# Accumulating scatters into one row per token, in a decoder layer with a two-choice mixture of experts

## The chip, the cores and the metric

The kernel runs on one core of a Trainium2 chip. The metric is device time in microseconds (us) for one execution; the times before are 431.61 us as the median of 3 runs (431.43 to 432.9). The profiled execution, from which all rows below come, took 433.23 us, with a span of 431.5 us from its first to its last instruction.

## The reference, cut to what matters

A decoder layer on x of shape (16, 128, 256): linear attention, cross attention, and a mixture of experts, each followed by a residual sum and a layer norm. Only the last part is touched:

```python
g = gelu(xt @ wg1 + bg1); probs = softmax(g @ wg2)      # 2048 tokens, 8 experts
top_vals, top_idx = top_k(probs, 2)                      # two choices per token
h = gelu(einsum('nd,edh->enh', xt, w_in))                # 256 -> 512
o = einsum('enh,ehd->end', h, w_out)                     # 512 -> 256
y = einsum('ne,end->nd', gates, o)                       # gates: top_vals at top_idx, else 0
x = layernorm(x + y)
```

The kernel gives each of a token's two copies half of the residual: a token's row is the sum of its two choices' rows, each already holding its share.

## The kernel before, in words

Five engines run programs of their own and meet at semaphores; the order of work on each engine is written out by hand. Tokens are scattered (line 497) into one bucket of DRAM rows per expert, `bkt`. Then the experts run over 24 tiles of bucket rows: tiles 0 to 14 (`BIG` = 15) hold 256 rows in two halves, tiles 15 to 23 (`SMALL` = 9) hold 128 rows in one half. `halves(t)` says which. The tables that say where a tile starts and whose expert it uses (`base`, `texp`, `down_f`) are worked out on VectorE in three parts: for the first `FULL` = 3 tiles, for the other large tiles, and for the small ones (`small_tiles`, placed behind `gated(3)`; the third increment of `s_tables`, line 930).

For a tile t: SyncE loads its rows (`tile_load`, line 399, up to `NX` = 7 tiles ahead); TensorE turns them (`tile_turn`, line 1286), multiplies up (`up`, 24 matmuls, line 326) and down (`down`, 24 matmuls in a large tile, 12 in a small one, line 1321), and in the middle of `down(t)` reads the expert of tile t+2; ScalarE takes two GELU copies (line 754); VectorE forms the low parts (`tile_low`, line 972; `hidden_low`, line 1150), finds each row's gate and home (`whose`, lines 979 to 983) and the gated result (`gated`, line 1158, one instruction a half, into `Y[t % 2]`); GpSimd writes each half by an indirect DMA, one DRAM row of 1 KB per partition (`put`, line 566). TensorE's order for its step t is `tile_turn(t+2)`, `up(t+1)`, `down(t)`; VectorE's is `tile_low(t+2)`, `hidden_low(t+1)`, `whose(t+2)`, `gated(t)`. `gated(t)` waits until `put(t-2)` has landed, because it writes the same buffer.

The DRAM array `parts` has a spare row for every row of every tile (rows without a token go there), then 2048 rows for the first choices and 2048 for the second. The last stage waits for all puts, loads both arrays (`PT[0]` on SyncE's queue, line 422, `PT[1]` on ScalarE's, line 769; 8 pieces of 256 KB each), adds them (even groups on VectorE, line 1193; odd groups on GpSimd, line 574), takes each row's mean and variance (lines 1197 to 1202), a power on GpSimd (line 581), a shift (line 1186), the normalised row on ScalarE (line 775), and stores (line 427).

Of the kernel before, what the change touches and what calls it, by code (L numbers as in the profile page):

```python
# [26 lines left out]
f32 = mybir.dt.float32  # L27
# [3 lines left out]
ALU = mybir.AluOpType  # L31
# [5 lines left out]
P = 128  # L37
# [5 lines left out]
GT = 2  # L43
# [14 lines left out]
RB, RG, RI = D, D + 2, D + 4  # L58
SPARE = MAXT * TW

# [9 lines left out]
def decoder_layer(nc, x, ctx, wpack, rows, vecs, wg1, bg1, wg2, w_in, w_out, out):  # L70
    bkt = nc.dram_tensor("bkt", (NE * CAP + TW, RW), f32).ap()
    parts = nc.dram_tensor("parts", (SPARE + 2 * NB * S, D), f32).ap()
    es = ExitStack()
    with es:  # L74
# [6 lines left out]
        def sem(name):  # L81
# [135 lines left out]
        EW_v = EW[:].rearrange("q e l (p n) -> q e l p n", p=2)  # L217
        PT = [EW[:, 2 * k:2 * k + 2, :, :].rearrange("q e l n -> q (e l n)").bitcast(f32)
              .rearrange("q (b d) -> q b d", b=NB) for k in range(2)]
        EWF = [scratch[:, 2048 + 1024 * p:3072 + 1024 * p] for p in range(2)]  # L220
# [61 lines left out]
        s_scat = [sem(f"s_scat{g}") for g in range(NG)]  # L282
        s_pad, s_padded = sem("s_pad"), sem("s_padded")
        s_tld = [sem(f"s_tld{k}") for k in range(NX)]
        s_tT, s_tTh, s_tTl = sem("s_tT"), sem("s_tTh"), sem("s_tTl")
# [7 lines left out]
        s_fy, s_outs = sem("s_fy"), sem("s_outs")  # L293
        s_fadd, s_fnm = sem("s_fadd"), sem("s_fnm")

# [10 lines left out]
        def halves(t):  # L306

            return HALVES if t < BIG else 1

        def upto(t):  # L310

            return HALVES * min(t, BIG) + max(t - BIG, 0)

        def put_of(r, f):

            return len(range(r, MAXT if f == 0 else BIG, 2))

# [31 lines left out]
        def _(sp):  # L349
# [27 lines left out]
            def emit(step, b, p, half):  # L377
# [4 lines left out]
                if step == "weights" and b >= 2:  # L382
                    if b >= 4:
                        sp.wait_ge(s_ewl, b - 3)
                    else:
# [4 lines left out]
                     "load/0 weights/0", emit, "load:15 weights:15 weights:16 weights:17")  # L390

            def tile_load(t):
                if t >= NX:
                    sp.wait_ge(s_y, upto(t - NX + 1))
                if t == BIG:
                    sp.wait_ge(s_tables, 3)
                n = halves(t)
                first = sp.value_load(base[0:1, t:t + 1], min_val=0, max_val=NE * CAP)
                sp.dma_start(TX[t % NX][:, 0:n, :], rows_of(bass.ds(first, n * P), n)).then_inc(s_tld[t % NX], 16)
# [18 lines left out]
            for f in range(HALVES):  # L418
                for r in range(2):
                    sp.wait_ge(s_put[r][f], 16 * put_of(r, f))  # L420
            for g in range(NB // GT):
                sp.dma_start(PT[0][:, GT * g:GT * g + GT, :],
                             parts[SPARE:SPARE + NB * S].rearrange("(s b) d -> s b d", b=NB)[:, GT * g:GT * g + GT, :])\
                  .then_inc(s_yld[g], 16)
            for g in range(NB // GT):
# [7 lines left out]
        def _(pool):  # L433
# [35 lines left out]
            pool.iota(along_i[:], [[1, 32]], base=0, channel_multiplier=0).then_inc(s_cst, 1)  # L469
            pool.iota(ids_i[:], [[P, NB], [NB * S, 2]], base=SPARE, channel_multiplier=1).then_inc(s_cst, 1)  # L470
            pool.iota(spare_i[:], [[TW, MAXT], [P, HALVES]], base=0, channel_multiplier=1).then_inc(s_cst, 1)
            pool.wait_ge(s_cst, 18)
# [87 lines left out]
            def put(t):  # L560

                pool.wait_ge(s_home, t + 1)
                for f in range(halves(t)):
                    pool.wait_ge(s_y, upto(t) + f + 1)
                    pool.nop(nofuse=True)
                    pool.indirect_dma_start(parts, bass.IndirectOffsetOnAxis(ap=home[:, t, f:f + 1], axis=0),  # L566
                                            Y[t % 2][:, f, :], None).then_inc(s_put[t % 2][f], 16)
            for t in range(MAXT):
                put(t)

            def sum_of_choices(g):
                rows = slice(GT * g, GT * g + GT)
                pool.wait_ge(s_yld[g], 32)
                pool.tensor_tensor(rows_all[:, rows, :], PT[0][:, rows, :], PT[1][:, rows, :], ALU.add).then_inc(s_fadd, 1)

            for g in range(NB // GT):
                rows = slice(GT * g, GT * g + GT)
                if g % 2 == 0:
                    sum_of_choices(g + 1)
                pool.wait_ge(s_fve, g + 1)  # L580
                pool.tensor_tensor(frs[:, rows], fve[:, rows], neghalf[:, 0:GT], ALU.pow).then_inc(s_frs, 1)
# [3 lines left out]
        def _(act):  # L585
# [179 lines left out]
            for f in range(HALVES):  # L765
                for r in range(2):
                    act.wait_ge(s_put[r][f], 16 * put_of(r, f))
            for g in range(NB // GT):
                act.dma_start(PT[1][:, GT * g:GT * g + GT, :],
                              parts[SPARE + NB * S:SPARE + 2 * NB * S].rearrange("(s b) d -> s b d", b=NB)[:, GT * g:GT * g + GT, :])\  # L770
                   .then_inc(s_yld[g], 16)
            for b in range(NB):
# [7 lines left out]
        def _(dve):  # L780
# [128 lines left out]
            def tables(lo, hi):  # L909

                n = hi - lo
                hit = passed[:, lo:hi, :] if lo else passed0[:]
                small(dve.tensor_tensor(end[:], start[:], ntile[:], ALU.add))
                small(dve.tensor_tensor(hit[:, :, 0:NE], end[:].unsqueeze(1).to_broadcast([P, n, NE]),
                                        along[:, lo:hi].unsqueeze(2).to_broadcast([P, n, NE]), ALU.is_le))
                small(dve.tensor_reduce(texp_f[:, lo:hi], hit[:, :, 0:NE], AX.X, ALU.add))
                small(dve.tensor_scalar(down_f[:, lo:hi], texp_f[:, lo:hi], -1.0, float(NE), ALU.mult, ALU.add))
                small(dve.tensor_scalar(texp[:, lo:hi], texp_f[:, lo:hi], float(NE - 1), None, ALU.min))
                rows = halves(lo) * P
                small(dve.scalar_tensor_tensor(origin[:, 0:NE], start[:], -float(rows), ecap[:], ALU.mult, ALU.add))  # L920
                if lo:
                    small(dve.scalar_tensor_tensor(origin[:, 0:NE], used[:], float(TW), origin[:, 0:NE], ALU.mult, ALU.add))
                small(dve.tensor_tensor(hit, along[:, 0:NE + 1].unsqueeze(1).to_broadcast([P, n, NE + 1]),
                                        texp_f[:, lo:hi].unsqueeze(2).to_broadcast([P, n, NE + 1]), ALU.is_equal))
                small(dve.tensor_tensor(hit, hit,
                                        origin[:].unsqueeze(1).to_broadcast([P, n, NE + 1]), ALU.mult))
                small(dve.tensor_reduce(base_f[:, lo:hi], hit, AX.X, ALU.add))
                small(dve.scalar_tensor_tensor(base_f[:, lo:hi], along[:, lo:hi], float(rows), base_f[:, lo:hi],
                                               ALU.mult, ALU.add))
                dve.tensor_scalar(base[:, lo:hi], base_f[:, lo:hi], float(NE * CAP), None, ALU.min).then_inc(s_tables, 1)  # L930
# [44 lines left out]
            def whose(t):  # L975

                n = halves(t)
                rows = TX[t % NX][:, 0:n, :]
                small(dve.tensor_scalar(mine[:, 0:n, :], rows[:, :, RB:RB + 2], down_f[:, t:t + 1], None, ALU.is_equal))
                small(dve.tensor_tensor(picked[:, :, 0:n, :], rows[:, :, RG:RG + 4].rearrange("p f (v k) -> p v f k", v=2),  # L980
                                        mine[:, 0:n, :].unsqueeze(1).to_broadcast([P, 2, n, 2]), ALU.mult))
                small(dve.tensor_reduce(gate[:, t, :, 0:n], picked[:, :, 0:n, :], AX.X, ALU.add))
                dve.tensor_tensor(home[:, t, 0:n], gate[:, t, 1, 0:n], spare_f[:, t, 0:n], ALU.max).then_inc(s_home, 1)
# [169 lines left out]
            def gated(t):  # L1153
                dve.wait_ge(s_dn, t + 1)
                for f in range(halves(t)):
                    if t >= 2:
                        dve.wait_ge(s_put[t % 2][f], 16 * (t // 2))
                    dve.scalar_tensor_tensor(Y[t % 2][:, f, :], bank[4 + t % 2][:, f * D:(f + 1) * D],  # L1158
# [30 lines left out]
            for g in range(NB // GT):  # L1189
                rows = slice(GT * g, GT * g + GT)  # L1190
                if g % 2 == 0:
                    dve.wait_ge(s_yld[g], 32)
                    small(dve.tensor_tensor(rows_all[:, rows, :], PT[0][:, rows, :], PT[1][:, rows, :], ALU.add))  # L1193
                else:
                    dve.wait_ge(s_fadd, g // 2 + 1)
                for b in range(GT * g, GT * g + GT):
# [12 lines left out]
        def _(pe):  # L1209
# [80 lines left out]
            def expert_of(t):  # L1290
                if t in (FULL, BIG):
                    pe.wait_ge(s_tables, 2 + (t == BIG))
                return pe.value_load(texp[0:1, t:t + 1], min_val=0, max_val=NE - 1)

# [343 lines left out]
```

## Time and profile before

| what | us |
|---|---|
| runs: median (lowest to highest of 3) | 431.61 (431.43 to 432.9) |
| profiled execution: its time, and its span | 433.23, 431.5 |
| busy in the span: TensorE, VectorE, ScalarE, GpSimd | 356.6, 307.0, 224.7, 219.7 |

Times are counted from the start of the span. "Busy" is an average over stages that have different limits, and a matmul's end is modelled; so the argument is made stage by stage: the tiles, from about 290 us to 405.84 us, and the last stage, from there to the end. A row of the view by stretches gives the stretch, its length, for TensorE's matmuls, its weight loads, VectorE, ScalarE and GpSimd the busy time with the count of instructions, then the clock granted to TensorE as a share of its full speed, the busy share of the 16 DMA engines, and the GB/s that they moved. A row of a timeline gives start, duration, engine, line, what was written from what, and in brackets the idle time ahead of it with what ended it; a row for several instructions has their count behind an x. A few matmul records can be missing.

### The profile page before, as it was taken

The page shows a single profiled execution, that of the slowest core. Times are in us where ns is not written, and L with a number is a line of the kernel's source. Part 1 is how long each engine was busy: PE and PEld are TensorE (multiplying, and loading weights), DVE is VectorE, ACT ScalarE, POOL GpSimd, SP SyncE. Part 2 cuts the span into 40 slices and gives each one's busy share as a digit, 9 for nine tenths or more (in the row PEclk, how much of TensorE's full clock was granted, in tenths as well). Part 3 has the DMA queues.
Part 4 walks back from the last instruction along what each step waited for, and adds up shares of the span by engine and source line. Part 5 has one row for each costly group of instructions (what it writes and reads, how often), then busy time and mean ns, then how long its engine had stood idle before and what let it go on. Part 6 is the DMA issues. An engine that isn't in the chain of part 4 may idle for free. (4 is left out here: it accounts for less than half of the span.)

```text
span 431.5 us, 12382 instructions
## 1 busy us (share of the span) xinstructions
PE 356.6 (83%) x4040; PEld 285.7 (66%) x4040; DVE 307.0 (71%) x890; ACT 224.7 (52%) x528; POOL 219.7 (51%) x286
## 2 busy tenths in 40 slices
PE   2968999999999999999798676769999999989200
PEld 1656787777877777777676454548889999867100
DVE  3876888888888888888668874685776665644193
ACT  3434666667666666667747354523644444333034
POOL 8344457576566756576437882445133333422273
PEclk9998999999999999999979885789999999999755
DMA  7520012220122202221012333256223222310393
GB/s 227 184 61 26 6 70 75 74 76 19 58 75 77 75 2 74 77 75 50 2 51 69 107 115 100 86 172 182 91 70 89 87 76 75 100 50 26 125 374 124
DMA packets 21228, 38.35 MB, mean 89 GB/s; under 512 B 3536, under 2 KB 10960, under 8 KB 21168
## 3 DMA queue, kind: packets, MB, share of 16 engines
q1 hardware_dynamic: 16608, 26.05, 19.2%
q0 software_dynamic: 3408, 9.41, 6.0%
q10 hardware_dynamic: 1152, 2.10, 1.3%
q8 instruction: 37, 0.61, 0.6%
q14 instruction: 23, 0.19, 0.2%
HBM read 24.70 MB, written 12.84 MB: 87 GB/s over the span
## 5 line engine op out<-in xcount | busy, mean ns | idle before, releaser
L566 POOL DMA_INDIRECT parts<-QKT,rows_all x39 | 37.8, 968 | 80.4 <-DVE QKT L1158 75.0
L326 PE MATMUL bank<-QS,EW 128*128 128x256 f16 (+1 forms) x384 | 62.1, 263 | 6.5 <-DVE XB L972 6.5
L482 POOL TENSOR_TENSOR rstd<-veps,neghalf 128x1 f32<-128x1 f32 x48 | 37.9, 789 | 38.2 <-DVE veps L834 38.0
L1150 DVE TENSOR_TENSOR R<-scratch,QV 128x512 f16<-128x512 f32 x39 | 26.8, 691 | 41.1 <-ACT scratch L754 33.2
L1321 PE MATMUL bank<-EW,QV 128*128 x312 | 49.1, 274 | 3.5 <-issue 3.0
L326 PE MATMUL bank<-XB,EW 128*128 128x256 f16 (+1 forms) x192 | 48.7, 261 | 0.0
L754 ACT ACTIVATE scratch<-bank 128x512 f32<-128x512 f32 x39 | 23.4, 600 | 46.3 <-PE bank L326 46.3
L326 PEld LDWEIGHTS bank<-QS,EW 128*128 x384 | 37.5, 100 | 13.0 <-issue 7.3
L497 POOL DMA_INDIRECT bkt<-REC,dest x32 | 33.9, 1060 | 21.3 <-DVE REC L876 13.1
L1077 DVE TENSOR_REDUCE NM<-bank 128x4 bf16<-128x512 f32 x64 | 39.6, 678 | 1.5 <-PE bank L1473 1.4
L689 ACT ACTIVATE rows_all<-bank 128x512 f32<-128x512 f32 x64 | 33.2, 603 | 9.4 <-PE bank L1507 9.4
L1321 PEld LDWEIGHTS bank<-EW,QV 128*128 128x128 f16 x312 | 29.8, 98 | 11.9 <-issue 7.3
L326 PE MATMUL bank<-XCTh,weights 128*128 128x128 f16 x256 | 27.9, 225 | 7.7 <-ACT rows_all L689 7.7
L326 PE MATMUL bank<-weights,XCTh 128*128 128x512 f16 (+1 forms) x128 | 31.8, 338 | 2.1 <-DVE XCTl L989 2.1
L1321 PE MATMUL bank<-EW,R 128*128 x156 | 32.7, 273 | 0.0
L326 PEld LDWEIGHTS bank<-XCTh,weights 128*128 128x128 f16 x256 | 21.4, 101 | 10.5 <-ACT rows_all L689 9.9
L604 ACT ACTIVATE QS<-bank 128x512 f16<-128x512 f32 (+1 forms) x24 | 12.5, 520 | 29.6 <-PE bank L1286 29.6
L511 POOL TENSOR_TENSOR QE<-QE,qrec 128x256 f32<-128x256 f32 x16 | 9.9, 621 | 30.8 <-DVE qrec L1033 30.8
L326 PE MATMUL bank<-XCTl,weights 128*128 128x128 f16 x128 | 24.0, 224 | 0.0
L754 ACT ACTIVATE QV<-bank 128x512 f16<-128x512 f32 x39 | 23.4, 601 | 0.0
L326 PE MATMUL bank<-weights,XCTl 128*128 128x512 f16 (+1 forms) x64 | 21.7, 338 | 0.0
L1229 PE MATMUL bank<-weights,NT 128*128 128x256 f32 x64 | 19.2, 427 | 2.6 <-DVE NT L1104 2.6
(234 smaller groups left out, 954.0 us busy)
## 6 DMA issues: line engine op xcount, KB each, us to landing
scratch<-w_in SPq DMA_DIRECT2D x8, 512.0 KB, 3.3
scratch<-w_out SPq DMA_DIRECT2D x8, 512.0 KB, 3.3
rows_all<-bkt SPq DMA_DIRECT2D x15, 262.0 KB, 3.0
XC<-x SPq DMA_DIRECT2D x16, 128.0 KB, 3.2
XC<-ctx SPq DMA_DIRECT2D x16, 128.0 KB, 3.1
EW<-parts SPq DMA_DIRECT2D x8, 256.0 KB, 6.9
EW<-parts ACTq DMA_DIRECT2D x8, 256.0 KB, 8.0
out<-rows_all SPq DMA_DIRECT2D x8, 256.0 KB, 2.1
```

Source lines behind the costliest of these rows:

```text
L326: last = pe.matmul(dst, a(c), b(c), start=(c == 0 and i == 0), stop=(c == n - 1 and i == 2))
L482: pool.tensor_tensor(rstd[n][p][:], veps[n][p][:], neghalf[:, 0:1], ALU.pow).then_inc(s_rs[n], 1)
L497: pool.indirect_dma_start(bkt, bass.IndirectOffsetOnAxis(ap=dest[:, k, b:b + 1], axis=0), REC[:, b, :], None)\
L511: pool.tensor_tensor(QE[p][:].rearrange("p (h d) -> p h d", h=NH), QE[p][:].rearrange("p (h d) -> p h d", h=NH), qrec[p][:].unsqueeze(2).t ...
L566: pool.indirect_dma_start(parts, bass.IndirectOffsetOnAxis(ap=home[:, t, f:f + 1], axis=0), Y[t % 2][:, f, :], None).then_inc(s_put[t % 2] ...
L604: act.activation(dst, src, ACT.Copy, scale=scale).then_inc(signal, 1)
L689: act.activation(EX[p][:, u, :, :], chunks(bank[SC_BANK[u]], 4), ACT.Exp, scale=DH ** -0.5)\
L754: act.activation(dst[t % 2][:, hc * g:hc * g + hc, 0:n * P], chunks(bank[2 * (t % 2) + g], hc, n * P), ACT.Gelu, scale=2.0 / WSCALE).then_ ...
L1077: dve.tensor_reduce(NM[p][:, u, 0:4], chunks(bank[NAT_BANK[u]], 4), AX.X, ALU.max, negate=True).then_inc(s_mx, 1)
L1150: dve.tensor_tensor(HL[t % 2][:, part, 0:n * P], HF[t % 2][:, part, 0:n * P], HH[t % 2][:, part, 0:n * P], ALU.subtract).then_inc(s_hl, 1)
L1229: last = pe.matmul(dst, a(c), b(c), start=(c == 0), stop=(c == KC - 1))
L1321: last = pe.matmul(bank[4 + t % 2][:, f * D:(f + 1) * D], a[t % 2][:, h, f * P:(f + 1) * P], b[:, h, :], start=(h == 0 and i == 0 and f == 0),
```

## The change

Each half of a tile is now added to the DRAM rows instead of written to them: a token has one row, and both choices go to it. So `parts` has 2048 rows and 256 spare ones, shared by all tiles. They are cleared beforehand by two DMAs from a blank tile, and a put waits until both halves of the tile before it have landed. The tiles come in another order: six large ones, then nine pairs of a large and a small one. `slot(t)` gives a tile's place in the tables. The last stage loads one array straight into `rows_all` (even groups on SyncE's queue, odd ones on ScalarE's), and the sums on VectorE and GpSimd are gone. The core of the diff:

```diff
-SPARE = MAXT * TW
+SPARE = TW
+ORDER = "B" * (BIG - SMALL) + "BS" * SMALL
-    parts = nc.dram_tensor("parts", (SPARE + 2 * NB * S, D), f32).ap()
+    parts = nc.dram_tensor("parts", (SPARE + NB * S, D), f32).ap()
...
         def halves(t):
-            return HALVES if t < BIG else 1
+            return HALVES if ORDER[t] == "B" else 1
+        def slot(t):
+            return ORDER[:t].count(ORDER[t]) + BIG * (ORDER[t] == "S")
...
             # SyncE, behind the last weight load
+            sp.dma_start(parts[SPARE:SPARE + NB * S].rearrange("(s b) d -> s b d", b=NB),
+                         blank[:, 0:D].unsqueeze(1).to_broadcast([P, NB, D])).then_inc(s_cleared, 16)
+            sp.dma_start(parts[0:SPARE].rearrange("(s b) d -> s b d", b=HALVES),
+                         blank[:, 0:D].unsqueeze(1).to_broadcast([P, HALVES, D])).then_inc(s_cleared, 16)
             def tile_load(t):
                 if t >= NX:
                     sp.wait_ge(s_y, upto(t - NX + 1))
-                if t == BIG:
+                if slot(t) == BIG:
                     sp.wait_ge(s_tables, 3)
...
-            for g in range(NB // GT):
-                sp.dma_start(PT[0][:, GT * g:GT * g + GT, :], ...
+            for g in range(0, NB // GT, 2):
+                sp.dma_start(rows_all[:, GT * g:GT * g + GT, :],
+                             parts[SPARE:].rearrange("(s b) d -> s b d", b=NB)[:, GT * g:GT * g + GT, :]).then_inc(s_yld[g], 16)
...
             def put(t):
                 pool.wait_ge(s_home, t + 1)
+                if t == 0:
+                    pool.wait_ge(s_cleared, 32)
+                for f in range(halves(t - 1) if t else 0):
+                    pool.wait_ge(s_put[(t - 1) % 2][f], 16 * put_of((t - 1) % 2, f, t))
                 for f in range(halves(t)):
                     pool.wait_ge(s_y, upto(t) + f + 1)
                     pool.nop(nofuse=True)
                     pool.indirect_dma_start(parts, bass.IndirectOffsetOnAxis(ap=home[:, t, f:f + 1], axis=0),
-                                            Y[t % 2][:, f, :], None).then_inc(s_put[t % 2][f], 16)
+                                            Y[t % 2][:, f, :], None, compute_op=ALU.add).then_inc(s_put[t % 2][f], 16)
...
             for g in range(NB // GT):
-                if g % 2 == 0:
-                    sum_of_choices(g + 1)
                 pool.wait_ge(s_fve, g + 1)
                 pool.tensor_tensor(frs[:, rows], fve[:, rows], neghalf[:, 0:GT], ALU.pow).then_inc(s_frs, 1)
...
             for g in range(NB // GT):
-                if g % 2 == 0:
-                    dve.wait_ge(s_yld[g], 32)
-                    small(dve.tensor_tensor(rows_all[:, rows, :], PT[0][:, rows, :], PT[1][:, rows, :], ALU.add))
-                else:
-                    dve.wait_ge(s_fadd, g // 2 + 1)
+                dve.wait_ge(s_yld[g], 16)
...
             def expert_of(t):
-                if t in (FULL, BIG):
-                    pe.wait_ge(s_tables, 2 + (t == BIG))
-                return pe.value_load(texp[0:1, t:t + 1], min_val=0, max_val=NE - 1)
+                if slot(t) in (FULL, BIG):
+                    pe.wait_ge(s_tables, 2 + (slot(t) == BIG))
+                return pe.value_load(texp[0:1, slot(t):slot(t) + 1], min_val=0, max_val=NE - 1)
```

The other changed lines count halves in the new order (`upto`, `put_of`), use `slot(t)` where the tables are read, and set the bases of the row numbers.

## Rows read from the trace of the kernel before

**Rows 1.** Busy time of each engine in stretches: tile steps, and the last stage.
```profile
319.45:353.51 34.06, 34.06 (x315) 30.80 (x314) 20.42 (x55) 15.97 (x30) 11.78 (x13) 1.00 0.31 95
368.82:371.77 2.95, 2.95 (x40) 2.64 (x39) 1.39 (x5) 1.47 (x3) 1.55 (x3) 1.00 0.41 122
371.77:375.88 4.11, 3.73 (x40) 2.82 (x39) 2.71 (x9) 1.47 (x3) 1.67 (x2) 1.00 0.38 116
375.88:392.48 16.60, 14.86 (x154) 11.46 (x153) 8.21 (x30) 5.88 (x12) 3.83 (x4) 1.00 0.15 51
409.62:424.60 14.98, 0.00 (x0) 0.00 (x0) 14.56 (x51) 6.55 (x12) 11.19 (x11) 0.50 0.85 314
```

**Rows 2.** Timeline of TensorE: six matmuls inside the up of a small tile.
```profile
373.22 0.35 PE L326 MATMUL bank<-QS,EW 128*128 128x128 f16 x2
373.47 0.35 PE L326 MATMUL bank<-QS,EW 128*128 128x128 f16 x2
```

**Rows 3.** Timeline of TensorE: the start of step 5, and the last matmuls.
```profile
313.37 0.60 PE L1286 MATMUL bank<-ident,rows_all 128*128 128x128 f32 x4
314.20 0.28 PE L326 MATMUL bank<-QS,EW 128*128 128x256 f16 x1 [0.23 <-DVE XB L972]
...
400.62 0.41 PE L1321 MATMUL bank<-EW,QV 128*128 x2 [0.39 <-DVE R L1150]
401.84 0.27 PE L1321 MATMUL bank<-EW,R 128*128 x1
```

**Rows 4.** Timeline of VectorE and SyncE's queue: the small tiles' table; a load.
```profile
313.29 0.17 DVE L930 TENSOR_SCALAR base<-base_f 128x9 int32<-128x9 f32 x1
326.20 0.87 DVE L1158 SCALAR_TENSOR_TENSOR QKT<-bank,rows_all 128x256 f32<-128x256 f32 x2
327.81 0.34 SPq L399 DMA_DIRECT2D rows_all<-bkt  x1
```

**Rows 5.** Timeline of GpSimd: the puts of a large tile, and the last put.
```profile
327.43 0.96 POOL L566 DMA_INDIRECT parts<-QKT,rows_all  x1 [3.45 <-DVE QKT L1158]
328.69 0.96 POOL L566 DMA_INDIRECT parts<-QKT,rows_all  x1 [0.30 <-issue]
...
403.38 0.96 POOL L566 DMA_INDIRECT parts<-QKT,rows_all  x1 [0.81 <-issue]
```

**Rows 6.** DMA issues (count, KB, median us to landing) and GpSimd's queue (packets, MB).
```profile
parts<-QKT,rows_all POOLq DMA_INDIRECT x39, 2.9
parts<-QKT,rows_all POOLq DMA_INDIRECT x1, 2.4
rows_all<-bkt SPq DMA_DIRECT2D x9, 131.0 KB, 2.2
q0 software_dynamic: 3408, 9.41, 6.0%
```

**Rows 7.** SyncE's queue before the tiles: last weight load, and a wait.
```profile
246.06 0.33 SPq L387 DMA_DIRECT2D scratch<-w_out  x1
...
SPq L404 <- DMA bkt<-REC,dest: 14.1, 1, 14.1
```

**Rows 8.** Timeline of the last stage: first loads, then VectorE.
```profile
405.84 3.78 SPq L422 DMA_DIRECT2D EW<-parts  x8
409.62 0.69 DVE L1193 TENSOR_TENSOR rows_all<-EW 128x512 f32<-128x512 f32 x1 [6.98 <-DMA EW<-parts]
412.26 0.75 DVE L1197 BATCH_NORM_STATS2 fst<-rows_all 128x6 f32<-128x256 f32 x2
413.41 0.69 DVE L1193 TENSOR_TENSOR rows_all<-EW 128x512 f32<-128x512 f32 x1
417.29 0.69 DVE L1193 TENSOR_TENSOR rows_all<-EW 128x512 f32<-128x512 f32 x1
```

**Rows 9.** TensorE after a long wait, and the stretch behind it.
```profile
288.22 0.28 PE L326 MATMUL bank<-QS,EW 128*128 128x256 f16 x1 [3.53 <-DVE XB L972]
...
290.00:292.00 2.00, 2.00 (x11) 1.40 (x10) 0.80 (x3) 0.00 (x0) 0.83 (x1) 0.50 0.61 155
```

More of the change, by code:

```diff
@@ L217, in decoder_layer @@
         EW_v = EW[:].rearrange("q e l (p n) -> q e l p n", p=2)
-        PT = [EW[:, 2 * k:2 * k + 2, :, :].rearrange("q e l n -> q (e l n)").bitcast(f32)
-              .rearrange("q (b d) -> q b d", b=NB) for k in range(2)]
         EWF = [scratch[:, 2048 + 1024 * p:3072 + 1024 * p] for p in range(2)]
@@ L283, in decoder_layer @@
         s_pad, s_padded = sem("s_pad"), sem("s_padded")
+        s_cleared = sem("s_cleared")
         s_tld = [sem(f"s_tld{k}") for k in range(NX)]
@@ L293, in decoder_layer @@
         s_fy, s_outs = sem("s_fy"), sem("s_outs")
-        s_fadd, s_fnm = sem("s_fadd"), sem("s_fnm")
+        s_fnm = sem("s_fnm")
         B_XC, B_QV, B_KK, B_QK, B_ST, B_O, B_S0, B_AO, B_X1, B_KV = 4, 0, 7, 0, 1, 3, 4, 6, 3, 2
@@ L306, in halves, with put_of @@
         def halves(t):
-            return HALVES if t < BIG else 1
+            return HALVES if ORDER[t] == "B" else 1
+        def slot(t):
+            return ORDER[:t].count(ORDER[t]) + BIG * (ORDER[t] == "S")
         def upto(t):
-            return HALVES * min(t, BIG) + max(t - BIG, 0)
-        def put_of(r, f):
-            return len(range(r, MAXT if f == 0 else BIG, 2))
+            return sum(halves(i) for i in range(t))
+        def put_of(r, f, end=MAXT):
+            return sum(halves(i) > f for i in range(r, end, 2))
         def past(row, back):
@@ L394, in tile_load @@
                     sp.wait_ge(s_y, upto(t - NX + 1))
-                if t == BIG:
+                if slot(t) == BIG:
                     sp.wait_ge(s_tables, 3)
                 n = halves(t)
-                first = sp.value_load(base[0:1, t:t + 1], min_val=0, max_val=NE * CAP)
+                first = sp.value_load(base[0:1, slot(t):slot(t) + 1], min_val=0, max_val=NE * CAP)
                 sp.dma_start(TX[t % NX][:, 0:n, :], rows_of(bass.ds(first, n * P), n)).then_inc(s_tld[t % NX], 16)
@@ L420, in _ @@
                     sp.wait_ge(s_put[r][f], 16 * put_of(r, f))
-            for g in range(NB // GT):
-                sp.dma_start(PT[0][:, GT * g:GT * g + GT, :],
-                             parts[SPARE:SPARE + NB * S].rearrange("(s b) d -> s b d", b=NB)[:, GT * g:GT * g + GT, :])\
-                  .then_inc(s_yld[g], 16)
+            for g in range(0, NB // GT, 2):
+                sp.dma_start(rows_all[:, GT * g:GT * g + GT, :],
+                             parts[SPARE:].rearrange("(s b) d -> s b d", b=NB)[:, GT * g:GT * g + GT, :]).then_inc(s_yld[g], 16)
             for g in range(NB // GT):
@@ L469, in _ @@
             pool.iota(along_i[:], [[1, 32]], base=0, channel_multiplier=0).then_inc(s_cst, 1)
-            pool.iota(ids_i[:], [[P, NB], [NB * S, 2]], base=SPARE, channel_multiplier=1).then_inc(s_cst, 1)
-            pool.iota(spare_i[:], [[TW, MAXT], [P, HALVES]], base=0, channel_multiplier=1).then_inc(s_cst, 1)
+            pool.iota(ids_i[:], [[P, NB], [0, 2]], base=SPARE, channel_multiplier=1).then_inc(s_cst, 1)
+            pool.iota(spare_i[:], [[0, MAXT], [P, HALVES]], base=0, channel_multiplier=1).then_inc(s_cst, 1)
             pool.wait_ge(s_cst, 18)
@@ L566, in put @@
                     pool.indirect_dma_start(parts, bass.IndirectOffsetOnAxis(ap=home[:, t, f:f + 1], axis=0),
-                                            Y[t % 2][:, f, :], None).then_inc(s_put[t % 2][f], 16)
+                                            Y[t % 2][:, f, :], None, compute_op=ALU.add).then_inc(s_put[t % 2][f], 16)
             for t in range(MAXT):
                 put(t)
[L571 to L574, printed above, removed]
             for g in range(NB // GT):
                 rows = slice(GT * g, GT * g + GT)
-                if g % 2 == 0:
-                    sum_of_choices(g + 1)
                 pool.wait_ge(s_fve, g + 1)
@@ L767, in _ @@
                     act.wait_ge(s_put[r][f], 16 * put_of(r, f))
[L768 to L771, printed above, removed]
+            for g in range(1, NB // GT, 2):
+                act.dma_start(rows_all[:, GT * g:GT * g + GT, :],
+                              parts[SPARE:].rearrange("(s b) d -> s b d", b=NB)[:, GT * g:GT * g + GT, :]).then_inc(s_yld[g], 16)
             for b in range(NB):
@@ L918, in tables @@
                 small(dve.tensor_scalar(texp[:, lo:hi], texp_f[:, lo:hi], float(NE - 1), None, ALU.min))
-                rows = halves(lo) * P
+                rows = TW if lo < BIG else P
                 small(dve.scalar_tensor_tensor(origin[:, 0:NE], start[:], -float(rows), ecap[:], ALU.mult, ALU.add))
@@ L978, in whose @@
                 rows = TX[t % NX][:, 0:n, :]
-                small(dve.tensor_scalar(mine[:, 0:n, :], rows[:, :, RB:RB + 2], down_f[:, t:t + 1], None, ALU.is_equal))
+                small(dve.tensor_scalar(mine[:, 0:n, :], rows[:, :, RB:RB + 2], down_f[:, slot(t):slot(t) + 1], None, ALU.is_equal))
                 small(dve.tensor_tensor(picked[:, :, 0:n, :], rows[:, :, RG:RG + 4].rearrange("p f (v k) -> p v f k", v=2),
@@ L1156, in gated @@
                     if t >= 2:
-                        dve.wait_ge(s_put[t % 2][f], 16 * (t // 2))
+                        dve.wait_ge(s_put[t % 2][f], 16 * put_of(t % 2, f, t))
                     dve.scalar_tensor_tensor(Y[t % 2][:, f, :], bank[4 + t % 2][:, f * D:(f + 1) * D],
```

## The prediction

> **What bounds the kernel now.** I read the stretches of the tile loop first, then TensorE's timeline inside them, then GpSimd's puts and their landings, and last the timeline of the end. Everything ahead of the tiles is only touched by the two clears.
>
> In the large tiles TensorE is the bound: six steps took 34.06 us with no idle time, 5.68 each [rows 1]. In the small ones it is not the array. One small step ran in 2.95 us; the next took 4.11, and the four after it 16.60, so 4.15 each, for the same 38 matmuls [rows 1]. In such a step three matmuls come 0.25 us apart, 83 ns each [rows 2]; I read this as TensorE being fed too slowly: instructions arrive at one pair of weight load and matmul every 83 ns, plus the stop in which the expert's number is read. Large tiles are worked off more slowly than they arrive, so a reserve piles up, and the first small steps live on it. The puts bound nothing: a tile's result waits for no put here. At the end VectorE is the bound: from 409.62 to 424.60 it is busy for 14.56 of 14.98 us [rows 1].
>
> The sum is made against the profiled execution; it took 433.23 us, 1.6 above the median of the runs, and I carry the difference over to 431.6.
>
> **The order of the tiles.** The code gives a large step 52 matmuls, 14 more than a small one. At 83 ns these add 1.16 to the 4.15 us that a small step takes to arrive [rows 1, 2], so a large one arrives in 5.31 us and is worked off in 5.68. Today this 0.37 is lost, since the reserve is full. In a pair it helps the small tile: 9.46 us in place of 5.68 + 4.15 = 9.83. Nine pairs give 3.3 us. The last down waits 0.39 us for VectorE [rows 3]; behind a large down that is covered. Together -3.7. Bounds: 0, if a pair just costs the sum; and -8.8, if small steps take 2.95 everywhere (1.2 us in each of the seven slow ones, and 0.4).
>
> **The first small tile comes at t = 7.** Its load needs the small tiles' table, whose last instruction ends at 313.46 [rows 4], behind `gated(3)` as before. SyncE issues a load 0.74 us after its condition is met (from 327.07 to 327.81 [rows 4]), so at 314.20, and 128 rows land 2.2 us after issue [rows 6]: 316.4. TensorE's step 5, which now begins with turning tile 7, began at 313.37 [rows 3]. So TensorE stops for 3.0 us, with `up(6)` and `down(5)` behind the stopped turn, and everything that follows them. The 0.23 that `up(6)` waited for VectorE [rows 3] goes: +2.8. Loads 8 and 9 queue behind load 7 on SyncE but are due two and three steps later. Bounds: 2.2, if the landing is faster, and 4.5, if the clock falls: after a wait of 3.53 us the granted clock was 0.50, the 1.2 GHz level, and 11 matmuls ran in 2 us in place of some 18 [rows 9], which is 0.8 us lost in each 2 us at that level.
>
> **The adding puts.** Call L the time from a put's issue to its landing. Plain, L is 2.4 us for a lone put and 2.9 in the median [rows 6]. No row has an adding put. From below it costs nothing more: 2.4. From above, it reads the old row first, in series, like a load of 128 rows, 2.2 us [rows 6]: 4.6. The transfer itself is small: 6.0% of 16 engines over 431.5 us, shared by 32 + 39 scatters [rows 6], is 0.36 us of each engine per scatter, and a second read can at most double that. I take 3.1: the lone put, 0.36 for a second read, and 0.3 for the reach to DRAM. It is nearer to the plain put than to the serial case, because so little of L is transfer.
>
> The Trainium skill (Collectives: The Full Stack, "The bandwidth ceiling: the fold count and why AG ≠ RS ≠ AR") says that an adding transfer is slower because it reads two sources, not because of the add. By that rule alone L would be 2.4 + 0.36 = 2.8, and the sum 0.6 us lower.
>
> Now a put waits for the put before it. Behind the waiting put on GpSimd stand only later puts; who waits for those is `gated(t+2)`. The second half of a tile is issued 1.26 us after the first [rows 5]. Between landing and next issue I allow 0.5, an estimate between the 0.30 gap of two puts in a row and the 0.75 from a VectorE result at 326.68 to the put at 327.43 [rows 4, 5]. A pair of tiles then needs 2 x (L + 0.5) + 1.26 = 8.5 us at L = 3.1, less than the 9.46 that TensorE takes; a large tile by itself 4.9, less than 5.68. So inside the loop the chain of puts costs nothing, TensorE covers it; the cover is gone from L = 3.6.
>
> At the end nothing covers it. Before, the last matmul ended at 402.11, its put was issued at 403.38, and the last stage began at 405.84 [rows 3, 5, 8]: 3.73 us. After, the small last tile must wait for the large one ahead of it. Its 12 matmuls end 1.31 us (12 x 5.68 / 52) behind the large one's. Counted from the large one's end: 1.27 to the first half's put, 1.26 to the second's, L, 0.5, and L again: 3.03 + 2L, or 1.72 + 2L after the last matmul. At 3.1 this is 7.9: +4.2. Bounds: +2.8 and +7.2.
>
> **The clears.** 2304 rows of 1 KB, 2.36 MB, are issued behind the last weight load at 246.06 [rows 7]. At the 314 GB/s of the last stage [rows 1] they take 7.5 us and land by about 257. SyncE issues nothing then: it waits 14.1 us for the bucket scatters before it loads a tile [rows 7]. Nothing, therefore; without this cover each us of lateness would go to the first tile loads.
>
> **The last stage.** The wait for the first rows stays: 405.84 to 409.62 [rows 8]; the first piece of each queue is 256 KB as before. Then VectorE: two groups took 3.88 us (413.41 to 417.29), and a group whose sum was made on GpSimd 1.15 (412.26 to 413.41) [rows 8]. Without sums eight groups take 9.2 in place of 14.98: -5.8. ScalarE's two rows of a group take 1.09 (6.55 us for 12 [rows 1]), so it just keeps up, and so does GpSimd, which loses its sums. The first loads' 2.1 MB need 6.7 us at 314 GB/s, within the 9.2. Bounds: -4.5, if loads and stores (4.2 MB in 13 us, as fast as that stretch ran) get in each other's way, and -6.3, if all four pairs of groups save 1.58.
>
> **The sum.** -3.7 + 2.8 + 4.2 - 5.8 = -2.5: 429.1 us. No change, for a measurement of this kernel, means within 0.5%, 429.45 to 433.77; so the forecast lies at the edge of that.
>
> **The rivals.**
> - *Adding puts bind the loop* (slower). From L = 3.6 the chain sets the pace and `gated` waits for buffers. For it: no row shows an adding put, and the upper bound is beyond the threshold; against it, the small share that the transfer has in L. At L = 4.0 a pair takes 10.26, 0.8 more, 7.2 in nine, and the end costs +6.0: 438. At 4.6 a pair takes 11.46, 18 us in nine, each of five large tiles ahead 0.7 more, and the end +7.2: 453.
> - *The reserve carries every small tile*: -8.8 in place of -3.7, so 424.0. For it: the 2.95 step; against it: the reserve lasted less than three steps, and one large tile refills only 0.37.
> - *The slow pace belongs to the small up itself*, and the order hides only the stop at the expert's number. Then a small step costs 24 x 83 ns, 12 matmuls of 0.109 and two turns, 3.52 us, and a pair 9.20: 0.63 x 9 + 0.4 = -6.1, which gives 426.7. For it: all four later steps; against it: the up within the step of 2.95 us. The Trainium skill (TensorE: Matmul & The Clock Gate, "Back-to-back issue gap") has such a rule: a stream of weight loads and matmuls of 128 columns runs at about 81 ns each, isolated ones faster. The row at 83 agrees, the step of 2.95 us does not.
>
> **How the numbers follow.** The forecast gets 0.50, binding puts 0.27, the reserve 0.12, the slow up 0.11. The likeliest one's own range is 426.5 to 432 (L from 2.6 to 3.6, and the order giving from 2 to 5). The range for 8 in 10 goes from 424.5, which leaves out a part of the reserve's case, to 440, which leaves out the upper part of the binding puts'. Faster by over 0.5%: 0.25 of the forecast's 0.50, and 0.21 of the two rivals below it, 0.46. Slower: 0.24 of the binding puts' 0.27, and 0.02 of the forecast, 0.26. Within: 0.28.
>
> **What would show it.** In the profile after: steps of pairs at about 9.4 us (8.6 for the reserve, 9.2 for the slow up, over 10 for binding puts); TensorE idle for some 3 us in front of tile 7's turn; puts landing about 3.1 us after issue; some 8 us from the last matmul to the first load of the last stage; VectorE's part of that stage 9.2 us. Wrong it would be above all through L; next, if the stop at tile 7 costs clock as well, or if loads and stores at the end collide.

## The result: 5.6% slower

The changed kernel took 457.43 us in the median of 10 runs (453.61 to 459.16), the one before 432.84 beside it; the ratio is 1.0559, with a 95% interval of 1.0525 to 1.0592. I had forecast 429.1. It went the way of the first rival, the adding puts that bind the loop, and further than the 453 that I gave for that rival's upper bound. In the profiled executions the span grew from 431.5 to 454.1 us, by 22.6: the stretch from the first put to the last stage grew from 114.67 (291.17 to 405.84) to 143.67, by 29.0, and the last stage shrank from 25.66 to 19.28, by 6.4.

Stretches of the profile after, columns as in [rows 1]: the step behind TensorE's stop and its first 2 us, two pairs of tiles, and the last stage.

```profile
315.99:323.16 7.17, 7.17 (x50) 5.88 (x51) 1.66 (x4) 2.45 (x5) 3.11 (x2) 0.76 0.76 157
...
316.00:318.00 2.00, 2.00 (x10) 1.51 (x11) 0.69 (x2) 0.38 (x1) 0.46 (x1) 0.51 0.78 210
...
340.65:349.55 8.90, 8.83 (x92) 7.80 (x91) 4.79 (x14) 4.03 (x9) 3.85 (x3) 1.00 0.53 89
372.25:383.71 11.46, 9.83 (x92) 7.97 (x91) 5.58 (x16) 3.86 (x9) 5.15 (x3) 1.00 0.42 74
...
434.82:454.10 19.28, 0.00 (x0) 0.00 (x0) 9.05 (x48) 8.62 (x16) 5.55 (x8) 0.50 0.60 218
```

A pair of a large and a small tile takes TensorE 8.90 us as long as it has not run into the buffers that wait for the puts, and 11.46 later. Why it takes longer is on GpSimd's timeline: the puts of a small, a large and a small tile.

```profile
362.30 2.06 POOL L578 DMA_INDIRECT parts<-QKT,rows_all  x1 [2.99 <-DVE QKT L1162]
367.52 1.55 POOL L578 DMA_INDIRECT parts<-QKT,rows_all  x1 [3.16 <-DVE QKT L1162]
369.38 1.56 POOL L578 DMA_INDIRECT parts<-QKT,rows_all  x1 [0.30 <-issue]
373.97 2.04 POOL L578 DMA_INDIRECT parts<-QKT,rows_all  x1 [3.04 <-DVE QKT L1162]
```

And the DMA issues of the whole kernel and of the put at 362.30 alone, and GpSimd's queue, read as [rows 6]:

```profile
parts<-QKT,rows_all POOLq DMA_INDIRECT x39, 3.9
parts<-QKT,rows_all POOLq DMA_INDIRECT x1, 4.5
q0 software_dynamic: 7152, 9.41, 12.1%
```

A plain put kept GpSimd for 0.96 us and the second half followed after 1.26 [rows 5]; an adding one keeps it for 1.55 or more, and the second half follows after 1.86. The small tile's put is issued at 362.30 and lands 4.5 us later; the next is issued at 367.52, 5.22 after it. From there to the next small tile's put, two halves, it is 6.45. Together 11.67 us for a pair, more than the 8.9 that TensorE needs. In the whole trace 22 of the 23 puts that wait for the tile before are issued 0.7 or 0.8 us after its landing; only the one behind TensorE's stop waits longer, for its own rows. So from the second tile on the puts follow one another as fast as their chain allows.

The profile names VectorE as what released these puts, but that is only the event that came last: the result that VectorE finished at 367.37 (366.89 and 0.48 more) is that of the tile behind, and the rows of the put at 367.52 had been ready since 362.0. VectorE itself waited for the puts, for the buffer that it writes, and TensorE then for VectorE, whose low parts stand behind `gated`. VectorE's and TensorE's timeline of the same stretch:

```profile
361.52 0.48 DVE L1162 SCALAR_TENSOR_TENSOR QKT<-bank,rows_all 128x256 f32<-128x256 f32 x1 [0.97 <-DMA parts<-QKT,rows_all]
...
366.89 0.48 DVE L1162 SCALAR_TENSOR_TENSOR QKT<-bank,rows_all 128x256 f32<-128x256 f32 x1 [2.48 <-DMA parts<-QKT,rows_all]
...
371.60 0.48 DVE L1162 SCALAR_TENSOR_TENSOR QKT<-bank,rows_all 128x256 f32<-128x256 f32 x1 [2.29 <-DMA parts<-QKT,rows_all]
373.18 0.48 DVE L1162 SCALAR_TENSOR_TENSOR QKT<-bank,rows_all 128x256 f32<-128x256 f32 x1 [1.10 <-DMA parts<-QKT,rows_all]
...
374.13 0.23 PE L330 MATMUL bank<-QS,EW 128*128 128x128 f16 x1 [1.29 <-DVE XB L976]
...
374.26 0.35 PE L330 MATMUL bank<-QS,EW 128*128 128x128 f16 x2
...
374.51 0.35 PE L330 MATMUL bank<-QS,EW 128*128 128x128 f16 x2
```

### The profile page after: what moved, and what is told of

Read it like the earlier page. It is cut to its first block and busy times, and to the rows that moved or that the text cites. A ratio compares the mean times of both kernels' runs of the same rounds, so it can differ in the third digit from the quotient of the medians.

```text
span 454.1 us, 12392 instructions
## 1 busy us (share of the span) xinstructions
PE 360.7 (79%) x4040; PEld 286.1 (63%) x4040; DVE 301.8 (66%) x886; ACT 223.9 (49%) x528; POOL 239.5 (53%) x282
## 3 DMA queue, kind: packets, MB, share of 16 engines
q0 software_dynamic: 7152, 9.41, 12.1%
## 5 line engine op out<-in xcount | busy, mean ns | idle before, releaser
L578 POOL DMA_INDIRECT parts<-QKT,rows_all x39 | 64.1, 1643 | 82.4 <-DVE QKT L1162 58.7
L330 PE MATMUL bank<-QS,EW 128*128 128x256 f16 (+1 forms) x384 | 64.5, 267 | 13.8 <-DVE XB L976 13.7
L330 PE MATMUL bank<-XB,EW 128*128 128x256 f16 (+1 forms) x192 | 49.7, 265 | 0.0
L1162 DVE SCALAR_TENSOR_TENSOR QKT<-bank,rows_all 128x256 f32<-128x256 f32 x39 | 18.2, 482 | 47.2 <-DMA parts<-QKT,rows_all 46.0
L1321 PEld LDWEIGHTS bank<-EW,QV 128*128 128x128 f16 x312 | 28.6, 98 | 11.9 <-issue 7.6
L779 ACT ACTIVATE rows_all<-rows_all,fnm,frs 128x256 f32<-128x256 f32 x16 | 8.6, 591 | 28.9 <-DVE fnm L1190 28.6
```

The costliest lines, as they stand in the source:

```text
L330: last = pe.matmul(dst, a(c), b(c), start=(c == 0 and i == 0), stop=(c == n - 1 and i == 2))
L1321: last = pe.matmul(bank[4 + t % 2][:, f * D:(f + 1) * D], a[t % 2][:, h, f * P:(f + 1) * P], b[:, h, :], start=(h == 0 and i == 0 and f == 0),
```

## The experiments

Each ran beside the kernel before on the same chip; a ratio is to that kernel, with its 95% interval. The theory is that the chain of adding puts binds: each waits for the one before it, and each takes longer than a plain one. Its rivals: the waiting alone, the adding alone, or the new order of the tiles.

**The chain without the adding.**

```diff
-   Y[t % 2][:, f, :], None, compute_op=ALU.add)
+   Y[t % 2][:, f, :], None)
```

> The changed kernel whose puts write instead of add, with the wait for the put before kept (so a token's row holds only the later choice). If the chain of adding puts binds (halves 1.86 us apart, landing 3.7 to 4.5, 0.7 to the next issue, 11.4 us a pair), a plain chain needs 2 x (2.4 + 0.7) + 1.26 = 7.5 us a pair, less than TensorE's 8.9, and the kernel takes about 424 us (432.8 - 8.2 for nine pairs + 2.6 for the stop at tile 7 + 3.0 at the end - 6.4 in the last stage). If the waiting itself binds, whatever the put does, it stays over 445. If the new order of the tiles is what costs, over 440.

428.81 us, 0.9863 (0.9798 to 0.9929). From its profile, GpSimd's puts of a large tile and the small one behind it, the landings of all puts, and the stretch of one pair:

```profile
384.95 0.96 POOL L578 DMA_INDIRECT parts<-QKT,rows_all  x1 [2.17 <-DMA parts<-QKT,rows_all]
386.21 0.96 POOL L578 DMA_INDIRECT parts<-QKT,rows_all  x1 [0.30 <-issue]
390.65 0.96 POOL L578 DMA_INDIRECT parts<-QKT,rows_all  x1 [3.48 <-DMA parts<-QKT,rows_all]
...
parts<-QKT,rows_all POOLq DMA_INDIRECT x39, 2.4
...
350.56:359.48 8.92, 8.82 (x92) 7.79 (x91) 5.44 (x16) 4.02 (x9) 2.90 (x4) 1.00 0.29 91
```

The puts still wait for one another, and the pair takes 8.92 us all the same. The waiting alone is not the cause. The chain is not far from binding here, though: I had expected a round of 7.5 us, but the second half of this tile landed 3.6 us after its issue, and the round to the next large tile's put, at 393.78, is 8.83. The run was 5 us slower than the 424 that I had expected. Two runs below account for 3 of them: the clock behind the stop cost 1.8 (the order alone), and the last stage gave 5.0 in place of 6.4. The kernel before, too, ran 1.1 us longer beside this run than the 432.8 that I had reckoned from.

**The adding without the chain.** The kernel before in the new order, with these lines:

```diff
+   for k in range(2):      # SyncE, behind the last weight load
+       sp.dma_start(parts[SPARE + k * NB * S:SPARE + (k + 1) * NB * S]..., blank[:, 0:D]...)
...
-   Y[t % 2][:, f, :], None)
+   Y[t % 2][:, f, :], None, compute_op=ALU.add)
```

> The kernel before in the new order of tiles, whose puts add into cleared rows, one row for each choice, so no put waits for the put before; the last stage is that of before. If only the chain binds, adding puts are hidden and it takes about 429 us (432.8 - 8.2 + 2.6 + about 2 for the later last landing). If the adding puts slow the loop by themselves, by the work on GpSimd or the traffic, it is over 445.

436.09 us, 1.0052 (1.0029 to 1.0075): 7 us more than expected, but 21 less than the changed kernel, and that with the longer last stage of before. Between it and the order alone, below, lie 0.007 of the time, 3 us; how much of these is the adding and how much the clears, which are larger here, is not told apart. GpSimd's timeline, a small tile, a large one and a small one, and the landings:

```profile
362.69 1.89 POOL L578 DMA_INDIRECT parts<-QKT,rows_all  x1 [2.91 <-DVE QKT L1170]
365.35 1.56 POOL L578 DMA_INDIRECT parts<-QKT,rows_all  x1 [0.76 <-DVE QKT L1170]
367.21 1.55 POOL L578 DMA_INDIRECT parts<-QKT,rows_all  x1 [0.30 <-issue]
371.67 1.90 POOL L578 DMA_INDIRECT parts<-QKT,rows_all  x1 [2.91 <-DVE QKT L1170]
...
parts<-QKT,rows_all POOLq DMA_INDIRECT x39, 3.9
```

The puts are as long as in the changed kernel and land as late, 3.9 us, but a pair takes 8.98 us (362.69 to 371.67). So the adding alone is not the cause either. As the landings are the same with a row for each choice, neither is it that the two choices meet in one row.

**The order alone**, plain puts, no chain, the last stage of before:

```diff
+ORDER = "B" * (BIG - SMALL) + "BS" * SMALL
-    return HALVES if t < BIG else 1
+    return HALVES if ORDER[t] == "B" else 1
...  # and slot(t), upto, put_of as in the change
```

> The kernel before with nothing but the new order of tiles. If the pairs run at 8.9 us where nothing binds them, nine of them save 8.2 us against 5.68 + 4.15, the stop at tile 7 costs 2.6, and it takes about 427 us. If the order is what costs, it is over 440.

432.87 us, 0.9982 (0.9956 to 1.0007): no cost, but no gain either, where I had expected 427. Two stretches of its profile, and six matmuls inside the up of a small tile:

```profile
314.84:322.02 7.18, 7.18 (x50) 5.83 (x51) 1.87 (x5) 2.45 (x5) 1.92 (x2) 0.76 0.56 152
348.36:357.29 8.93, 8.82 (x93) 7.79 (x92) 5.44 (x16) 4.03 (x9) 3.21 (x3) 1.00 0.31 92
```

```profile
349.57 0.28 PE L331 MATMUL bank<-QS,EW 128*128 128x128 f16 x2
...
349.74 0.28 PE L331 MATMUL bank<-QS,EW 128*128 128x128 f16 x2
...
349.91 0.28 PE L331 MATMUL bank<-QS,EW 128*128 128x128 f16 x2
```

The pairs do run at 8.93 us. The gain went into the stop and the step behind it: 2.65 us of waiting for tile 7, and then a step of 7.18 us with a granted clock of 0.76 on average. At full clock it holds a small turn and a large tile's up and down, 50 matmuls at 0.109 us, some 5.4; the lower clock cost 1.8. From where step 5 could have begun, 312.2, to the last matmul's end at 398.9 it is 86.7 us, against 88.7 before [rows 3]. With the 4.4 of the stop taken off, the order itself gives 6.5, an estimate from these two profiles.

**The changed kernel in the old order.**

```diff
-ORDER = "B" * (BIG - SMALL) + "BS" * SMALL
+ORDER = "B" * BIG + "S" * SMALL
```

> The changed kernel with the old order of tiles, all large ones first. If the chain of adding puts binds, the order hardly matters: 15 large puts at 1.86 + 3.7 + 0.8 = 6.4 us and 9 small ones at 4.4 + 0.7 = 5.1 make 142 us, as many as now, so 457 us within 4. If the new order is what costs, it falls below 445.

454.63 us, 1.0483 (1.0443 to 1.0523), within what was expected of the chain. Small tiles by themselves, which took about 4.15 us each when TensorE set the pace [rows 1], now have their puts 4.4 to 5.0 us apart:

```profile
391.41 1.56 POOL L578 DMA_INDIRECT parts<-QKT,rows_all  x1 [3.13 <-issue]
395.89 1.55 POOL L578 DMA_INDIRECT parts<-QKT,rows_all  x1 [2.92 <-DVE QKT L1162]
400.30 1.56 POOL L578 DMA_INDIRECT parts<-QKT,rows_all  x1 [2.86 <-DVE QKT L1162]
```

**The changed kernel with the stop avoided.**

```diff
-ORDER = "B" * (BIG - SMALL) + "BS" * SMALL
+ORDER = "B" * 8 + "SB" * 7 + "SS"
```

> The changed kernel with its small tiles starting one step later (eight large tiles, seven pairs of a small and a large one, two small ones), so that tile 8 and not tile 7 waits for the small tiles' table. If the chain of adding puts binds, it takes as long as with the old order, 454.5 us within 2, since the sum of the puts is the same. If TensorE's stop at tile 7 and its clock are a real part of the loss, it falls by 4.5 from 457.4 to 453; if the order were the cause, to below 445.

457.26 us, 1.0571 (1.0528 to 1.0614): as slow as the changed kernel, a miss by 3 of what I expected of the chain, but in its direction. TensorE's stop is worth nothing where the puts set the end. Why the old order is some 3 us faster than both mixed ones is not settled; a small tile's put is mostly 4.4 to 4.7 us ahead of the next there, and 4.9 to 5.3 in the mixed orders.

**The better order with plain puts**, the kernel before with the same one line:

```diff
+ORDER = "B" * 8 + "SB" * 7 + "SS"
```

> The kernel before, plain puts without a chain, with nothing but a new order of tiles: eight large ones, seven pairs of a small and a large one, two small ones. With the order of the change the stop at tile 7 cost 2.65 us and the lower clock behind it 1.8. If these ate the gain of the pairs, they are gone here and it takes about 428 us (432.9 - 4.5), faster than the kernel before by some 5. If the pairs gain nothing in the first place, it stays at 432 to 434.

428.69 us, 0.9904 (0.9877 to 0.9931): faster than both kernels, by some 4 us on the one before. The step in which the other order had stopped, the turn of the first small tile that follows it, and one pair:

```profile
314.31:320.39 6.08, 5.84 (x54) 5.07 (x53) 4.88 (x13) 2.66 (x5) 1.99 (x2) 1.00 0.45 102
...
320.39 0.38 PE L1291 MATMUL bank<-ident,rows_all 128*128 128x128 f32 x2
...
343.30:352.23 8.93, 8.83 (x93) 7.79 (x92) 5.44 (x16) 4.03 (x9) 3.21 (x3) 1.00 0.31 92
```

No wait ahead of the turn, no fall of the clock; the pair is the same. The two orders differ by 0.0078 of the time, 3.4 us, where stop and clock had cost 4.4: most of the order's gain had gone there.

**The last stage alone**, on the kernel before:

```diff
-   sp.dma_start(PT[0][:, GT * g:GT * g + GT, :], ...   # 8 pieces on SyncE's queue, 8 on ScalarE's
+   sp.dma_start(rows_all[:, GT * g:GT * g + GT, :], ... # 4 and 4, the first choices' array
-   small(dve.tensor_tensor(rows_all[:, rows, :], PT[0]..., PT[1]..., ALU.add))
-   sum_of_choices(g + 1)
```

> The kernel before with the last stage of the change alone: it loads one array, that of the first choices, and sums nothing, so the second choices are left out of the result. If the stage is bound by VectorE, it gives the 6.4 us that the changed kernel's last stage shows: about 427.5. If loads and stores get in each other's way, less than 4.5: over 429.5.

428.09 us, 0.9885 (0.9850 to 0.9920), so 5.0 us with an interval of 3.5 to 6.5. In its profile the stage takes 19.85 us (407.15 to 427.0), 5.8 less than before, and VectorE goes from group to group in 1.15:

```profile
407.15 1.76 SPq L422 DMA_DIRECT2D rows_all<-parts  x4
411.00 0.75 DVE L1189 BATCH_NORM_STATS2 fst<-rows_all 128x6 f32<-128x256 f32 x2 [7.07 <-DMA rows_all<-parts]
413.23 0.75 DVE L1189 BATCH_NORM_STATS2 fst<-rows_all 128x6 f32<-128x256 f32 x2
414.38 0.74 DVE L1189 BATCH_NORM_STATS2 fst<-rows_all 128x6 f32<-128x256 f32 x2
```

**What they say together.** Taken in ratios, with the last stage's 0.0115 put back where it is gone: the order alone 0.998; with the chain of plain puts 0.998 (0.9863 + 0.0115, known to 0.007); with adding puts and no chain 1.005; with both 1.067 (1.0559 + 0.0115). Each of the two costs nothing or 3 us; together they cost 30. That is what a threshold does: the puts are off the path until their round is longer than TensorE's pair. Plain puts in a chain come just up to it, 8.83 against 8.93 in the pair shown; adding ones, with some 11.5, are far over.

## Why the prediction was wrong

*The step that failed* is the one on the adding puts, "I take 3.1", and with it "a pair of tiles then needs 8.5 us". It had the mechanism, a chain that costs nothing as long as TensorE's pair is longer, but three terms of the chain were too small. L was taken as 3.1; it is 3.9 in the median, and 4.2 to 4.6 for the small tiles' puts within the pairs. The 0.3 in it for the reach to DRAM stood on no row. The 1.26 between two halves was carried over from plain puts; it is 1.86, since GpSimd works 1.55 us on an adding put in place of 0.96. The hand-over was put at 0.5; from landing to next issue it is 0.7 (362.30 + 4.5 to 367.52). The pair came out at 11.5 in place of 8.5. The threshold was off with them: with 1.86, 0.7 and TensorE's measured 8.93 the chain binds from L = 2.8 and not from 3.6, so it would have bound at 3.1 as well.

Within L, "a second read can at most double" the transfer was wrong as well. With 32 scatters into the buckets at 48 packets each, as before (3408 packets for 71 [rows 6]), the 39 adding puts have (7152 - 1536) / 39 = 144 packets each, three times as many. The queue's share, 12.1% of 16 engines over 454.1 us less those 32 at 0.36, leaves 1.1 us of each engine per adding put, in place of 0.36. The rule in the Trainium skill (Collectives: The Full Stack, "The bandwidth ceiling: the fold count and why AG ≠ RS ≠ AR"), stated there for ReduceScatter, two reads for one and nothing for the add, would have twice the reads; the trace has three times the packets and the time, and the trace decides. The small share of transfer in L had pulled the estimate to the plain end of the bounds, but the landing grew by 1.5 us (2.4 in the plain chain, 3.9 here). The transfer grew by 0.7 of these and GpSimd's own work, which L counts in, by 0.6; how the two overlap no run shows.

*At the end* I had 7.9 us from the last matmul to the last stage; it is 19.3 (415.49 to 434.82). The formula held for the puts of two tiles behind the last matmul, but the chain was already two tiles late by then: the put at 415.58 is the second half of tile 20.

*The upper price*, 453 at L = 4.6, lies near the measured time by luck in its split: its pair of 11.46 us is the one measured, but made of a longer L than the trace has, with the 1.26 and 0.5 held fixed. In the profiles the rival's terms come to +22 us, and the span grew by 22.6. Most of the rest up to 457.4 is in the runs: the kernel before ran 1.2 us longer beside it than the 431.6 reckoned from, and the profiled execution after is 1.5 us below the median.

*The order*: I had 9.46 us a pair and a gain of 3.7; it is 8.93 and 6.5. In the up of a small tile in a pair the matmuls come three in 0.17 us, 56 ns each, in the run with the order alone, where by themselves they came at 83 [rows 2]. I read this as large tiles feeding the reserve better than the 0.37 that I worked out; no run tests that. It is not the pairing alone: in the changed kernel, where TensorE stops for 1.29 us ahead of the up, the matmuls of such a pair come three in 0.25 us again, 83 ns each (374.26 to 374.51). The rule of the Trainium skill that the prediction weighed (TensorE: Matmul & The Clock Gate, "Back-to-back issue gap"), some 81 ns at 128 columns, fits these and not the ones at 56. The rivals bracketed the pair, 9.20 and 8.63.

*The stop at tile 7*: 3.0 us forecast, 2.56 measured; the fall of the clock, which stood only in the bound of 4.5, did come, and stop and clock cost 4.4 in the kernel with the order alone. In the changed kernel it made no difference, as the run with the stop avoided shows.

```profile
315.99 0.66 PE L1286 MATMUL bank<-ident,rows_all 128*128 128x128 f32 x2 [2.56 <-DMA rows_all<-bkt]
```

*The clears* cost nothing that shows, as forecast: the first put is issued at 291.15, before at 291.17. *The last stage* gave 6.4 in the changed kernel's profile and 5.0 by itself, where 5.8 was forecast.

## What to carry to other kernels

A transfer that is off the path can be made longer, and can be made to wait for the one before it; doing both makes a chain with a longer round, and that round must stay below the loop's. Price every term of the round (work on the issuing engine, landing, hand-over) for the new kind of transfer, not for the old one, and when a forecast stands 10% below its threshold with an unmeasured term in it, give the other side more than a quarter. And when steps of work are reordered, look at what the first of them needs: here a table that was due late cost most of what the order gave.

## What the runs showed of the hardware

An adding scatter of 128 rows of 1 KB took 1.55 to 2.06 us on GpSimd, 144 packets, and 3.9 us to land in the median, against 0.96 (at most 1.31), 48 and 2.4 to 2.9 for a plain one. TensorE's granted clock fell to 0.51, the 1.2 GHz level, after a stop of 2.56 us, and the step behind it took 7.17 us in place of some 5.4. Matmuls of 128 columns in a small tile's up came three in 0.17 us, 56 ns each, in pairs with large tiles and without a stop (349.57 to 349.91), and three in 0.25 us, 83 ns each, where small tiles followed one another [rows 2] or TensorE had just stopped (374.26 to 374.51).
